# First attention by sequence in 64x64 quarters of TensorE, and last experts with tokens on partitions and one down projection

**Profile.** The page is one execution under the profiler, slowest core; times in us unless marked ns, Lnnn a source line. Parts: engine busy times, 40 slices in busy tenths (PEclk is TensorE's granted clock), DMA queues, the critical chain, the costliest instruction groups (busy, mean ns, idle before and its releaser), DMA issues. The chain is left out here.

```text
span 2223.0 us, 41275 instructions; the slowest of 8 cores (2203.7 to 2223.0 us)
## 1 busy us (share of the span) xinstructions
PE 1830.7 (82%) x16390; PEld 1545.2 (70%) x16390; DVE 1263.7 (57%) x2592; ACT 1002.8 (45%) x1794; POOL 681.0 (31%) x585
## 2 busy tenths in 40 slices
PE   5999985997999979699999999999577545336787
PEld 4888873775889869588888888888456324325674
DVE  3555546764377756566776767767112399433551
ACT  2333323664778734366666666666122122012541
POOL 2191007883888732222122221221101022011200
PEclk9999996998999989699999999999656666556796
DMA  2000002320212000311222112220200200002100
GB/s 57 1 1 1 1 3 112 131 100 23 70 53 69 21 2 1 80 46 62 64 64 60 53 60 64 64 61 26 82 1 7 69 26 11 0 19 43 50 10 13
DMA packets 48914, 93.56 MB, mean 42 GB/s; under 512 B 13050, under 2 KB 31766, under 8 KB 48720
## 3 DMA queue, kind: packets, MB, share of 16 engines
q1 hardware_dynamic: 37066, 84.54, 12.2%
q10 hardware_dynamic: 11658, 6.39, 1.2%
HBM read 90.72 MB, written 0.20 MB: 41 GB/s over the span
## 5 line engine op out<-in xcount | busy, mean ns | idle before, releaser
L1987 ACT ACTIVATE x_sc<-x_sc 125x896 f32<-125x896 f32 x216 | 207.0, 958 | 246.2 <-DVE x_sc L2055 241.3
L1880 PE MATMUL ps<-x_tok,x_sc 125*64 125x97 f32 x6912 | 315.0, 250 | 0.0
L1880 PEld LDWEIGHTS ps<-x_tok,x_sc 125*64 125x64 f32 x6912 | 295.2, 138 | 17.7 <-issue 14.1
L2055 DVE TENSOR_TENSOR x_sc<-x_sc,ps 125x896 f32<-125x896 f32 x216 | 218.7, 1080 | 73.7 <-PE ps L1861 73.7
L1982 ACT COPY x_sc<-ps 125x448 f32<-125x448 f32 x432 | 201.8, 555 | 11.3 <-PE ps L1848 9.2
L1948 POOL TENSOR_TENSOR x_diag<-ident,x_negmax 112x448 fp32r<-112x448 f32 x36 | 33.6, 933 | 552.1 <-DVE x_negmax L2047 552.1
L1846 PE MATMUL ps<-x_q_high,x_k_high 96*125 96x448 f32 x432 | 171.1, 396 | 23.4 <-ACT x_sc L1982 20.7
L368 ACT ACTIVATE a_expo<-a_expo 112x448 f32<-112x448 f32 x112 | 64.7, 577 | 254.4 <-DVE a_expo L390 254.4
L2038 DVE TENSOR_TENSOR x_top<-x_top,x_sc 125x896 f32<-125x896 f32 x144 | 157.3, 1092 | 19.4 <-ACT x_sc L1982 4.8
L1363 POOL TENSOR_TENSOR f_h_low<-f_h,f_h_high 128x448 fp32r<-128x448 f32 x128 | 154.4, 1229 | 34.1 <-ACT f_h_high L1399 32.4
L208 POOL TENSOR_SCALAR stat<-moments 112x4 f32<-112x4 f32 (+1 forms) x42 | 9.6, 229 | 505.3 <-DVE moments L195 505.3
(11 more groups left out here) (486 smaller groups left out, 4102.9 us busy)
## 6 DMA issues: line engine op xcount, KB each, us to landing
x_tok<-in_ctx SPq DMA_DIRECT2D x36, 568.4 KB
x_kT<-in_ctxT SPq DMA_DIRECT2D x36, 562.5 KB
x_raw<-in_ctx SPq DMA_DIRECT2D x32, 568.4 KB
f_gates<-gate_rows SPq DMA_DIRECT2D x8, 896.0 KB
f_w<-in_L_ffn_ew SPq DMA_DIRECT2D x12, 256.0 KB
f_raw<-in_L_ffn_WfcT SPq DMA_DIRECT2D x10, 256.0 KB
f_raw<-in_L_ffn_WprojT SPq DMA_DIRECT2D x10, 256.0 KB
x_top_tok<-in_ctx SPq DMA_DIRECT2D x4, 568.4 KB
```

The costliest lines, as they stand in the source:

```text
L1880: last = nc.tensor.matmul(mixed_of[SIDE * j:SIDE * j + SIDE, k, 0:DC + 1], sc[:, n % 2, c, at:at + SIDE], tok[:, n % CONTEXTS, c, :], star ...
L1987: nc.scalar.activation(part, part, ACT.Exp).then_inc(s["probs"], 1)
L2055: nc.vector.tensor_tensor(part, part, under(g.ps[0:LP, SHIFTS, 0:R], CE), ALU.add).then_inc(s["shifted"], 1)
```

**Timings so far.**

- time, median of 3 runs: 2228.17 us (2226.42 to 2233.25)
- profiled execution, its own time: 2224.76 us
- span of its slowest core (2203.7 to 2223.0 us over the cores): 2223.0 us
- TensorE (PE) busy: 1830.7 us, 82%
- VectorE (DVE) busy: 1263.7 us, 57%
- ScalarE (ACT) busy: 1002.8 us, 45%
- GpSimd (POOL) busy: 681.0 us, 31%
- first attention, first and last start of its score matmuls: 39.2 to 314.9 us
- last experts, first matmul of the logits, and of the up projection: 2172.2 and 2178.6 us

**Reference program.**

```python
# x: (32, 56, 128); ctx: (32, 1500, 96)
# first: 16 heads of 64, causal
xn = layernorm(x)
q, k, v = ((xn @ W).reshape(32, 56, 16, 64).transpose(0, 2, 1, 3) for W in (Wq, Wk, Wv))   # 128x1024 each
p = softmax(where(causal, q @ k.T * 64 ** -0.5, -inf))
x = x + (p @ v).transpose(0, 2, 1, 3).reshape(32, 56, 1024) @ Wo + bo
...
# last: 4 experts share Wi and Wo and differ by a rank-4 addition; 2 of 4 are used
xn = layernorm(x)
s = softmax(xn @ Wg.T + bg)                      # 4 scores; w keeps the two largest, the rest 0
h = relu((xn @ Wi.T)[:, :, None, :] + einsum('bser,efr->bsef', einsum('bsd,erd->bser', xn, A), B))
x = x + einsum('bse,bsed->bsd', w, einsum('bsef,df->bsed', h, Wo))
```

**Patch.** In the first attention one 64x64 block of scores belongs to one sequence and one head: the even head of a pair sits in rows 0 to 63 of the array, the odd one in rows 64 to 127; the first sequence of the tile goes to columns 0 to 63, the second to 64 to 127. A scores step covers all 16 heads of a tile (32 matmuls, 56 columns each, into two banks). Queries and keys are made in blocks of four tiles, 448 columns at a time. The sums of the exponentials and the division are done before the transposition, the mixing takes the values as weights, so that its output is already transposed, and the output bias is added to x by GpSimd ahead. In the last experts the up projections have tokens as weights and 512 columns, the rank is padded from 4 to 32 so that the four experts lie in four row groups, the gates are applied at the relu, the four hidden rows are summed, and one transposition and one down projection follow. Routing and experts share a stage.

The diff, without the removed lines, which stand in the kernel above:

```diff
+    wo, bo = sb("a0_wo", [128, C, D]), sb("a0_bo", [P, D])
     kernel = StateKernel(nc, g, sb)
     normalize(nc, g, "a0_norm", g.x, [
         (wq[:], w["L0_attn_Wq"]), (wk[:], w["L0_attn_Wk"]), (wv[:], w["L0_attn_Wv"]),
+        (wo[:], w["L0_attn_Wo"].rearrange("(c p) d -> p c d", p=128)), (bo[:], rows(w["L0_attn_bo"], P)),
+        *kernel.loads(w)])
+    qT, kT = sb("a0_qT", [128, 2, C * g.W + SIDE - S]), sb("a0_kT", [128, 2, C * g.W])
+    probs = sb("a0_probs", [128, 2, C, 2, SIDE])
+    negmax, sums, inverse = (sb(f"a0_{n}", [128, 2, 2, C]) for n in ("negmax", "sums", "inverse"))
+    v = sb("a0_v", [128, TB, C, DH])
+    rows_to = sb("a0_rows_to", [SIDE, TB, SIDE], BF16)
+    causal = sb("a0_causal", [SIDE, C, S], BF16)
+    pT = g.workT[:, 0:C * 128].rearrange("p (c q) -> p c q", c=C)
+    onT = g.keyT[:, 0:C * P].rearrange("p (c q) -> p c q", c=C)
+    wv_of = wv[:].rearrange("k (c j d) -> k c j d", j=2, d=DH)
+    SCORES, TURNS, MIXES, QUERIES, KEYS = 0, 2, 4, 6, 7
+    side = lambda j: slice(SIDE * j, SIDE * j + SIDE)
+    tokens = lambda j: slice(SIDE * j, SIDE * j + S)
+    scores_of = lambda j: g.ps[:, SCORES + j, 0:C * S].rearrange("p (c k) -> p c k", c=C)
+    probs_of = lambda t, j: probs[:, t % 2, :, j, 0:S]
+    mixed_of = lambda j: g.ps[side(j), MIXES + j, 0:HALF * P].rearrange("p (c q) -> p c q", c=HALF)
+    values_of = lambda b: g.ps[:, QUERIES + b, :]
+    projection = g.ps[0:P, QUERIES, 0:D]
...
+            def queries(f):
+                c, b = f % C, f // C
+                pe.wait_ge(s["q_kept"], f)
+                nc.tensor.matmul(g.ps[:, QUERIES, 0:g.W], wq[:, c * 128:(c + 1) * 128], g.block_of(g.xnT, b), start=True,
+                                 stop=True).then_inc(s["q"], 1)
+
+            def keys(f):
+                c, b = f % C, f // C
+                pe.wait_ge(s["k_kept"], f)
+                nc.tensor.matmul(g.ps[:, KEYS, 0:g.W], wk[:, c * 128:(c + 1) * 128], g.block_of(g.xnT, b), start=True,
+                                 stop=True).then_inc(s["k"], 1)
+
+            def values(t, b):
+                for j in range(2):
+                    last = nc.tensor.matmul(values_of(b)[tokens(j), :], g.sequence_of(g.xnT, TB * t + b),
+                                            wv_of[:, :, j, :], start=True, stop=True)
+                last.then_inc(s["v"], 1)
+
+            def scores(t):
+                pe.wait_ge(s["q_kept"], featured(t))
+                pe.wait_ge(s["k_kept"], featured(t))
+                if t > 0:
+                    pe.wait_ge(s["shifted"], 2 * t)
+                u = t // g.BT % 2
+                for j in range(2):
+                    nc.tensor.matmul(scores_of(j), rows_to[:].rearrange("k b q -> k (b q)"), causal[:], start=True,
+                                     stop=False, skip_group_check=True)
                 for c in range(C):
+                    for j in range(2):
+                        for b in range(TB):
+                            at = columns(t, b, c)
+                            last = nc.tensor.matmul(scores_of(j)[side(b), c, :], qT[side(j), u, at:at + SIDE],
+                                                    kT[side(j), u, at:at + S], start=False, stop=(c == C - 1),
+                                                    skip_group_check=True)
+                last.then_inc(s["scores"], 1)
+
+            def turn_probs(t):
+                pe.wait_ge(s["probs"], 2 * t + 2)
+                if t > 0:
+                    pe.wait_ge(s["pT_kept"], 2 * t)
+                for n in range(2):
+                    for c in range(HALF):
+                        last = nc.tensor.transpose(g.ps[:, TURNS + n, c * 128:(c + 1) * 128],
+                                                   probs[:, t % 2, HALF * n + c, :, :].rearrange("p j k -> p (j k)"),
+                                                   g.ident[:])
+                    last.then_inc(s["probs_turned"], 1)
+
+            def mix(t, n):
+                pe.wait_ge(s["pT_kept"], 2 * t + n + 1)
+                if n == 0:
+                    pe.wait_ge(s["v_kept_0"], TB * t + TB)
+                    pe.wait_ge(s["v_kept_1"], TB * t + TB)
+                if t + n > 0:
+                    pe.wait_ge(s["o_kept_0"], 2 * t + n)
+                    pe.wait_ge(s["o_kept_1"], 2 * t + n)
+                for c in range(HALF):
+                    for b in range(TB):
+                        for j in range(2):
+                            last = nc.tensor.matmul(mixed_of(j)[:, c, b * S:(b + 1) * S], v[tokens(j), b, HALF * n + c, :],
+                                                    pT[tokens(j), HALF * n + c, SIDE * b:SIDE * b + S], start=True, stop=True)
+                last.then_inc(s["mixed"], 1)
+
+            def project(t):
+                pe.wait_ge(s["o_kept_0"], 2 * t + 2)
+                pe.wait_ge(s["o_kept_1"], 2 * t + 2)
                 for c in range(C):
+                    last = nc.tensor.matmul(projection, onT[:, c, :], wo[:, c, :], start=(c == 0), stop=(c == C - 1))
                 last.then_inc(s["projected"], 1)
 
+            for f in range(C):
+                queries(f)
+                keys(f)
+            pe.wait_ge(s["pads_set"], 6)
+            for t in range(g.T):
+                more = C + TB * t < FEATURES
+                scores(t)
+                if t > 1:
+                    pe.wait_ge(s["added"], t - 1)
+                if t > 0:
+                    pe.wait_ge(s["v_kept_0"], TB * t)
+                    pe.wait_ge(s["v_kept_1"], TB * t)
+                if more:
+                    queries(C + TB * t)
+                    keys(C + TB * t)
+                if t > 0:
+                    mix(t - 1, 0)
+                if more:
+                    queries(C + TB * t + 1)
+                    keys(C + TB * t + 1)
+                if t > 0:
+                    mix(t - 1, 1)
+                pe.wait_ge(s["q_kept"], min(C + TB * t + TB, FEATURES))
+                pe.wait_ge(s["k_kept"], min(C + TB * t + TB, FEATURES))
+                values(t, 0)
+                values(t, 1)
+                turn_probs(t)
+                if t > 0:
+                    pe.wait_ge(s["v_kept_0"], TB * t + 1)
+                    pe.wait_ge(s["v_kept_1"], TB * t + 1)
+                    project(t - 1)
+            mix(g.T - 1, 0)
+            mix(g.T - 1, 1)
             pe.wait_ge(s["added"], g.T - 1)
             project(g.T - 1)
...
+            link = in_order(pool, s["pads_set"])
+            link(nc.gpsimd.memset(qT[:, :, C * g.W:], 0.0))
+            link(nc.gpsimd.memset(probs[:], 0.0))
+            for b in range(TB):
+                link(nc.gpsimd.tensor_copy(rows_to[:, b, :], g.ident_b[0:SIDE, 0:SIDE]))
+            link(nc.gpsimd.memset(causal[:], 0.0))
+            link(nc.gpsimd.affine_select(out=causal[:], in_=causal[:], compare_op=ALU.is_ge, fill=NEG, base=0,
+                                         pattern=[[0, C], [-1, S]], channel_multiplier=1))
+            nc.gpsimd.tensor_tensor(g.x[:], g.x[:], under(bo[:], g.T), ALU.add).then_inc(s["biased"], 1)
             kernel.taps_of_states(pool)
 
...
+            def largest(t, j):
+                dve.wait_ge(s["scores"], t + 1)
+                nc.vector.tensor_reduce(negmax[:, t % 2, j, :], scores_of(j), AX_X, ALU.max, negate=True)\
+                    .then_inc(s["max_taken"], 1)
+
+            def shift(t, j):
+                dve.wait_ge(s["max_taken"], 2 * t + j + 1)
+                if t > 1:
+                    dve.wait_ge(s["probs_turned"], 2 * t - 2)
+                nc.vector.tensor_tensor(probs_of(t, j), scores_of(j), over(negmax[:, t % 2, j, :], S), ALU.add)\
+                    .then_inc(s["shifted"], 1)
+
+            def total(t, j):
+                dve.wait_ge(s["exps"], 2 * t + j + 1)
+                nc.vector.tensor_reduce(sums[:, t % 2, j, :], probs_of(t, j), AX_X, ALU.add).then_inc(s["summed"], 1)
+
+            def scale(t, j):
+                dve.wait_ge(s["summed"], 2 * t + j + 1)
+                nc.vector.reciprocal(inverse[:, t % 2, j, :], sums[:, t % 2, j, :]).then_inc(s["inverse"], 1)
+                dve.wait_ge(s["inverse"], 2 * t + j + 1)
+                nc.vector.tensor_tensor(probs_of(t, j), probs_of(t, j), over(inverse[:, t % 2, j, :], S), ALU.mult)\
+                    .then_inc(s["probs"], 1)
+
...
+            dve.wait_ge(s["pads_set"], 6)
+            dve.wait_ge(s["biased"], 1)
+            for t in range(g.T):
                 if t == INVERT_AT:
                     kernel.invert(dve)
+                if t > 1:
                     add(t - 2)
+                largest(t, 0)
+                largest(t, 1)
+                shift(t, 0)
+                shift(t, 1)
+                if t > 0:
+                    keep_mix(t - 1, 0)
+                total(t, 0)
+                total(t, 1)
+                scale(t, 0)
+                scale(t, 1)
+                if t > 0:
+                    keep_mix(t - 1, 1)
+                keep_values(t, 0)
```

(218 more changed lines are left out.)

55 lines of the change are left out of this document (6 added, 49 removed).

**Forecast.** TensorE was taken to bound the first attention, with VectorE busy half the time. From 2228 us, minus 55 (first attention), 14 (last experts) and 4 (faster quarters) gave 2155 us, range 2112 to 2190.

**After the run.** Change in run time: -5.3%.

The changed kernel takes 2110.46 us (median of 4 runs, 2108.82 to 2111.36) against 2228.17 us (3 runs, 2226.42 to 2233.25). The ratio of the means is 0.9466, with an interval of [0.9446, 0.9486], so about 119 us less. Slow executions, in which the cores of one die take longer at a lower granted clock, are left out of all times here, among them one of 2393.36 us of the kernel before, with which its median would be 2230.71. The profiled execution took 2111.36 us, with a span of 2109.6 us on its slowest core.

The account below looks back on a forecast made before the run.

Parts of the forecast that it names:

- the first attention: First attention stage: takes about 245 us in place of 300, minus 55, more if 56 columns run faster than 97.
- the last experts: End of the kernel: up matmuls begin beside routing and a short tail follows, minus 14 us with larger weight loads paid.
- the cost of a quarter's record: First attention, scores and mixing: 64 records a tile each at the cross-attention's 0.043 us, so 2.75 us each.
- VectorE stays hidden: First attention: VectorE needs about 9 us a tile and stays hidden, except in the last four tiles.
- faster quarters: First attention: a further 4 us taken off the kernel time for quarters faster than priced.
- Queries and keys: First attention: 0.42 us a record at 448 columns, so 3.4 us a tile.
- Values: First attention: estimated at 2.1 us a tile with halves overlapping.
- The last tiles: First attention: the last four tiles make no queries and wait for the softmax, so VectorE is not hidden there.
- undisturbed earlier tiles: First attention: a tile takes 14.5 us with gaps, against about 17.5 before.
- the up projections: Last experts: they begin beside routing but still cold, at half clock, roughly 22 us for both tiles.
- the tail after them: Last experts: a tail of 8 us follows the up matmuls.
- The strongest way to the other side: First attention: quarters in different rows do not overlap, 0.11 us a record, about 8 us more a tile, kernel near 2290.

**Why the prediction was wrong: right direction, quarters sized too slow.**

The kernel went from 2228.2 to 2110.5 us, ratio 0.9466 [0.9446, 0.9486]. The prediction said 2155 us, range 2112 to 2190. The direction and the places of the gain were right; the sizes were too small at both ends, by 28 us in the first attention (83 us less in place of 55, with 4 more allowed) and by 11.5 us in the last experts (25.5 in place of 14).

**Main cause of the measured outcome.** The first attention ends at 246.1 us in place of 329.5 (means over the cores), and TensorE, its bound before at 50.00 busy of 50 us, has about 202 us of matmuls in the stage in place of about 295 (slowest core of each). The largest single item is the scores: 66.2 us of matmul time before, 18.5 after. Only 12 us of these 48 come from skipping the blocks of scores between two sequences; 36 come from neighbouring matmuls that lie in four different 64x64 quarters of the array and run at once: with the same 32 matmuls a tile issued one quarter after the other, the scores took 54.0 us, 0.053 a record instead of 0.018, the stage ended 36 us later on the cores at whole clock and the kernel took 2160.6 us. The rest of the stage's gain is the mixing (58.3 to 39.0 us), the transposes (52.9 to 19.9 us for probabilities and attended rows together) and the mask and bias matmuls (30.2 to 8.8 us). The last experts gave the other 25.5 us: with the experts of before put back, logits to store took 49.3 us again in place of 21.3.

**Step that failed: the cost of a quarter's record.** An f32 matmul shows as two records in the profile, and a tile's scores have 64. The prediction took 0.043 us a record from the cross-attention, whose matmuls alternate between two column halves with 97 columns, for scores and mixing alike. That is a price for two tiles of the array at a time, and for longer matmuls. The scores of the change alternate among four quarters with 56 columns and cost 0.018: 1.16 us a tile in place of 2.75, which makes 25 us over 16 tiles. With the scores alternating between column halves alone or row halves alone it was 0.030, so about half of the miss is the step to a smaller matmul (97 columns and 125 rows to 56 and 64) at two tiles of the array, and half the step from two tiles to four. The mixing uses only the two diagonal quarters and took 0.036, so 2.28 us a tile in place of 2.75, another 7.5 us. That it is slower than the 0.030 of the scores in two halves stays open. With the 11 us of the next step taken off, the two terms make about 22 of the 28 us. The prediction did allow for faster quarters, but with 4 us. The Trainium skill, page "TensorEngine Tiling (Array Packing)", section Tiling Modes, lists 64x64 as four tiles that work independently in rows and columns; the runs agree, with 0.053, 0.030 and 0.018 us for one, two and four of them. For the upper bound the Trainium skill, in section Theoretical Speedup of the same page, gives up to a factor of two for each small side; the gain measured is 2.9 times for four and not four times.

**Step that missed on the other side: VectorE stays hidden.** By its busy time it does, with 37 of 60 us. But its multiplication by the inverse sums reads both operands from SBUF, and beside long GpSimd instructions it took 2.63 and 2.53 us in one tile and 2.76 and 3.61 in the next, in place of 0.62; TensorE waited 2.7 and 3.9 us for them. With GpSimd's long instructions left out all 32 took 0.63 us at most and the stage ended 10.7 us earlier (four cores at whole clock against the mean of the changed kernel). So the change gives back about 11 us that the prediction did not have. The Trainium skill, page "SBUF — State Buffer", section "SBUF: two separate sides", calls the port pair of VectorE and GpSimd an exclusive lock, which a VectorE operation with two SBUF inputs needs against a GpSimd operation that reads SBUF; the trace agrees, since all eight slowed multiplications of the slowest core end 0.48 or 0.49 us after the GpSimd instruction beside which they began.

**Steps that held.** Queries and keys were put at 0.42 us a record and 3.4 us a tile; the two groups of one query and one key matmul took 1.7 us each. Values were put at 2.1 us and took 1.93, the projection at 1.9 and took 1.97. The last tiles, which make no queries and keys, do wait for the softmax: TensorE stands still four times for 1.95 us, for a VectorE copy of mixed values that comes behind softmax instructions in VectorE's order. On the slowest core their scores start 12.0 to 13.6 us apart, while undisturbed earlier tiles took 11.7 to 12.3, which had been put at 14.5. A part of this is the clock, granted at half for stretches of it: with GpSimd's long instructions left out, on a core that had the whole clock, it was 10.6.

**Last experts: right mechanism, the up projections sized too long.** They do start beside the routing, and the tail after them takes 8.6 us against 8 predicted. But they last 12 us, not 22. The larger part is the clock: it was expected at half throughout, as before the change for the first 26 us after the logits on the slowest core, and was whole again about 6 us after them, so that the second eight records took 3.69 us in place of 6.06. A tile at whole clock took 4.7 us here; by an estimate from that, both tiles take 9.4 us at whole clock and 19 at half, so the clock is worth 7 of the 10 us, and 3 lie in the price of a record, whose working the prediction does not show. Why the clock came back earlier is not settled. The low-rank parts of the four experts lie in four groups of 32 rows and run at once, 1.13 us a tile; with all four in one group that was 3.68, and the stretch from logits to store grew by 8 us. That overlap is a part of the gain and hardly of the miss: without it both tiles would take about 29 us at half clock, by the same kind of estimate (32 records at twice the 0.46 us of whole clock), well over the 22 predicted.

**The strongest way to the other side**, that quarters in different rows do not overlap, fell: row halves alone gave 0.030 us a record, as column halves did.

**What to carry to other kernels.**

Where an attention's heads and sequences fit into 64 rows and 64 columns, give each its quarter of TensorE, and let neighbours in the program alternate among all four: here the order of the loops alone was worth 36 us, with the same instructions. To price such matmuls, take a row that has the same number of tiles at work and the same width; a row with two tiles and 97 columns was 2.4 times too slow. Before calling VectorE hidden, look for its operations with two SBUF operands beside long GpSimd work.

**What the runs showed of the hardware.**

- Matmuls in f32 with 64x64 weights and 56 columns: 0.053 us a record when neighbours stay in one quarter, 0.030 when they alternate between two, 0.018 among four; two that differ in rows (and in PSUM bank) and two that differ in columns gave the same. Four groups of 32 rows with 512 columns: 0.14 us a record, against 0.46 in one group.
- A VectorE multiplication of 128x448 f32 with both operands in SBUF: 0.62 us alone, 2.76 and 3.61 beside GpSimd operations of 3.44 and 3.68 us; it ends about 0.48 us after the GpSimd operation.
- Before the change TensorE ran the first attention at whole clock (granted 1.00), busy 50.00 of 50 us. With the change it was busy 42.5 of 50 us from 200 us on and was granted 0.81 on average. The same matmuls of the values, 1.93 us at the whole clock of 2.4 GHz, then took up to twice that, as at 1.2 GHz:

```profile
199.07 3.67 PE L586 MATMUL ps<-a_wv,xnT 128*56 128x512 f32 x8
```

That pauses of TensorE brought this about was seen beside it and not tried. With GpSimd's long instructions left out TensorE made the same four pauses of about 1.95 us, and on one core it kept the whole clock through the first three, so a single one of them was not enough there.
